# A flamingo block on one core: first layer norm folded into the q projection, 64-row products spread over four quarters of the array, and a new order of each engine's work in the attention stage

### What does this kernel compute?

```python
x = x + tanh(g_xattn[0]) * xattn(_layernorm(x), ctx_1024, ...)
x = x + tanh(g_ffn[0]) * moe(_layernorm(x), ...)

def xattn(emb, context, Wq, Wk, Wv, Wu, bu, qn_w, qn_b, kn_w, kn_b):
    q, k, v = emb @ Wq.T, context @ Wk.T, context @ Wv.T      # [B, S, 1024], split in 16 heads of 64
    q, k = layernorm_per_head(q, qn_w, qn_b), layernorm_per_head(k, kn_w, kn_b)
    attn = softmax(q @ k.T / sqrt(64))                        # per sequence and head, 64 x 64
    return (attn @ v) @ Wu.T + bu
```

### What does the change do?

The inputs x and the context come in a second copy with features on the partitions, in chunks of four tiles, so the two input transposes, the first norm's scaling of x and its power go. The mean of the first norm is taken out of the q weights by a product with a centring matrix, done once; its variance enters through a larger epsilon of the q norm (the token's variance plus 1e-5, times 1e-5). The inverse root is a logarithm and an exponential on ScalarE and one Newton step of four small instructions on GpSimd. The low parts of the inputs and the addition of the output bias move from VectorE to GpSimd. Tanh moves to the beginning, and a table set is loaded by hand behind it. Scores now cycle through all four combinations of row half and column half of the array, in one loop over both sequences; probabilities times values alternates the row half from one product to the next. All five engines' orders within a step are written anew, with work for tiles s-3 to s+3 in one step; the q squares, for example, are taken two tiles ahead. The mixture of experts is as before, but for where some of its buffers lie.

```diff
+            for n, src in enumerate((g_xattn, g_ffn)):
+                sc.dma_start(gates[:, n:n + 1], src.rearrange("(a n) -> a n", a=1).partition_broadcast(P).rearrange("p a n -> p (a n)")).then_inc(gates_in, 16)
+            sc.wait_ge(gates_in, 32)
+            nc.scalar.activation(tg[:, :], gates[:, :], ACT.Tanh).then_inc(tanh_ready, 1)
+            sc.preload_act_table_set("natural_log_exp_and_others")
+            for n, (ready, count) in ((2, (w_in[2], 16)), (0, (w_centred, 2)), (1, (w_centred, 3))):
...
+            def high_part(t):
+                if has(t):
+                    tokens, loaded = token_columns(t)
+                    sc.wait_ge(c_loaded[t // CK % 2], loaded)
+                    if t >= 2:
+                        sc.wait_ge(v_done[0], t - 1)
+                    nc.scalar.activation(xc_hi[:, t % 2, :, :], tokens, ACT.Copy).then_inc(xhi_ready, 1)
+            def square(n, j, t):
+                if has(t):
+                    sc.wait_ge(proj_done[n][j], t + 1)
+                    if t >= 1:
+                        sc.wait_ge(ss_ready[n], t)
+                    nc.scalar.activation(sq[:, n, j * 512:j * 512 + 512], ps[2 * n + j][:, :],
+                                         ACT.Square, scale=HD ** -0.5).then_inc(sq_ready[n][j], 1)
+            def log_variance(n, t):
+                if has(t):
+                    sc.wait_ge(ss_ready[n], t + 1)
+                    if n == 0:
+                        sc.wait_ge(epsq_ready, t + 1)
+                    nc.scalar.activation(ln_var[:, n, :], ss[:, n, :], ACT.Ln, bias=eps_of(n, t)).then_inc(ln_done[n], 1)
+            def inverse_root(n, t):
+                if has(t):
+                    sc.wait_ge(ln_done[n], t + 1)
+                    if t >= 1:
+                        sc.wait_ge(rstd_ready[n], t)
+                    nc.scalar.activation(root[:, n, :], ln_var[:, n, :], ACT.Exp, scale=-0.5).then_inc(root_ready[n], 1)
...
+            def step(s):
+                if s == 1:
+                    load_experts()
+                transposed(0, 0, s)
+                values(0, s)
+                square(1, 1, s + 1)
+                transposed(1, 0, s)
+                transposed(1, 1, s)
+                square(1, 0, s + 1)
+                probabilities(0, s - 1)
+                probabilities(1, s - 1)
+                expert_weights(s + 2)
+                square(0, 0, s + 2)
+                log_variance(1, s + 1)
+                inverse_root(1, s + 1)
+                outputs(1, s - 1)
+                outputs(0, s - 1)
+                square(0, 1, s + 2)
+                transposed(0, 1, s + 1)
+                high_part(s + 3)
+                exponential(s)
+                log_variance(0, s + 2)
+                values(1, s + 1)
+                inverse_root(0, s + 2)
...
+            def token_eps(t):
+                if has(t):
+                    gp_.wait_ge(mv_ready, t + 1)
+                    if t >= 4:
+                        gp_.wait_ge(rstd_ready[0], t - 3)
+                    nc.gpsimd.tensor_scalar(eps_of(0, t), mv[:, t % 2, 1:2], LN_EPS, LN_EPS, ALU.add, ALU.mult).then_inc(epsq_ready, 1)
+            def low_part(t):
+                if has(t):
+                    gp_.wait_ge(xhi_ready, t + 1)
+                    nc.gpsimd.tensor_tensor(xc_lo[:, t % 2, :, :], token_columns(t)[0], xc_hi[:, t % 2, :, :].bitcast(F32),
+                                            ALU.subtract).then_inc(xlo_ready, 1)
+            def variance(n, t):
+                if has(t):
+                    gp_.wait_ge(ss_ready[n], t + 1)
+                    if n == 0:
+                        gp_.wait_ge(epsq_ready, t + 1)
+                    nc.gpsimd.tensor_scalar(var_eps[:, n, :], ss[:, n, :], eps_of(n, t), None, ALU.add).then_inc(nw_step[n], 1)
+            def newton_step(n, t):
+                if has(t):
+                    gp_.wait_ge(root_ready[n], t + 1)
+                    nc.gpsimd.tensor_tensor(newton[:, n, :], root[:, n, :], root[:, n, :], ALU.mult).then_inc(nw_step[n], 1)
+                    gp_.wait_ge(nw_step[n], 4 * t + 2)
+                    nc.gpsimd.tensor_tensor(newton[:, n, :], newton[:, n, :], var_eps[:, n, :], ALU.mult).then_inc(nw_step[n], 1)
+                    gp_.wait_ge(nw_step[n], 4 * t + 3)
+                    nc.gpsimd.tensor_scalar(newton[:, n, :], newton[:, n, :], -0.5, 1.5, ALU.mult, ALU.add).then_inc(nw_step[n], 1)
+                    gp_.wait_ge(nw_step[n], 4 * t + 4)
+                    if t >= 1:
+                        gp_.wait_ge(n_ready[n][0], t)
+                        gp_.wait_ge(n_ready[n][1], t)
+                    nc.gpsimd.tensor_tensor(rstd[:, n, :], root[:, n, :], newton[:, n, :], ALU.mult).then_inc(rstd_ready[n], 1)
+            def normalise_rows(t):
+                if has(t):
+                    gp_.wait_ge(rinv_ready, t + 1)
                     pv = prob[:, :, :, :].rearrange("p a b n -> p (a b) n")
                     nc.gpsimd.tensor_tensor(pv, pv, rinv[:, :].unsqueeze(2).to_broadcast([P, 2 * PAIRS, S]), ALU.mult).then_inc(p_ready, 1)
...
+            def output_bias(t):
+                if has(t):
+                    gp_.wait_ge(tgbu_ready, 1)
+                    gp_.wait_ge(bn_done, t + 1)
+                    nc.gpsimd.tensor_tensor(x_res[:, t, :], x_res[:, t, :], tgbu[:, :], ALU.add).then_inc(xp_ready, 1)
...
+            def step(s):
+                variance(0, s)
+                newton_step(0, s)
+                normalise_rows(s - 2)
+                output_bias(s + 1)
+                variance(1, s)
+                newton_step(1, s)
+                expert_weights(s - 3)
+                second_rstd(s - 3)
+                token_eps(s + 1)
+                low_part(s + 2)
...
+            def residual(t):
+                if has(t):
+                    ve.wait_ge(y_done, t + 1)
+                    ve.wait_ge(xp_ready, t + 1)
+                    nc.vector.scalar_tensor_tensor(x_res[:, t, :], ps[7][:, 0:D], tg[:, 0:1], x_res[:, t, :], ALU.mult, ALU.add).then_inc(y_read, 1)
...
+            def step(s):
+                residual(s - 2)
+                token_statistics(s + 3)
+                scale(0, 0, s + 1)
+                scale(0, 1, s + 1)
+                sum_squares(1, s + 1)
+                second_statistics(s - 2)
+                maximum(1, s)
+                maximum(0, s)
+                less_maximum_of(1, s)
+                less_maximum_of(0, s)
+                sum_squares(0, s + 2)
+                scale(1, 1, s + 1)
+                scale(1, 0, s + 1)
+                row_sums(s)
+                row_inverses(s)
...
+            pe.wait_ge(centre_ready, 1)
+            pe.wait_ge(w_in[0], 16)
+            for j in range(2):
+                nc.tensor.matmul(ps[j][:, :], centre[:, :], w_raw[:, 0, j * 512:(j + 1) * 512], start=True, stop=True).then_inc(wc_done, 1)
...
+            def project_qk(n, j, t):
+                if has(t):
+                    if t == 0:
+                        pe.wait_ge(w_ready, n + 1)
+                    pe.wait_ge(xlo_ready, t + 1)
+                    if t >= 1:
+                        pe.wait_ge(n_ready[n][j], t)
+                    project(ps[2 * n + j][:, :], t, n, n, j).then_inc(proj_done[n][j], 1)
+            def project_v(j, t):
+                if has(t):
+                    if t == 0:
                         pe.wait_ge(wv_ready, 1)
+                    else:
+                        pe.wait_ge(sub_ready[j], t)
+                    project(ps[4 + j][:, :], t, 1, 2, j).then_inc(v_done[j], 1)
+            def transpose_qk(n, j, t, bank_free):
+                if has(t):
+                    bank_free(j, t)
+                    pe.wait_ge(n_ready[n][j], t + 1)
+                    for a in range(4):
+                        c0 = (4 * j + a) * P
+                        last = nc.tensor.transpose(ps[6 + j][:, a * P:(a + 1) * P], qk_n[:, n, c0:c0 + P], ident[:, :])
+                    last.then_inc(t_done[n][j], 1)
...
+            def scores(t):
+                if has(t):
+                    for j in range(2):
+                        pe.wait_ge(v_ready[j], t + 1)
+                    for n in range(2):
+                        for j in range(2):
+                            pe.wait_ge(T_ready[n][j], t + 1)
+                    for a in range(PAIRS // 2):
+                        for b in range(2):
+                            for j in range(2):
+                                for h in range(2):
+                                    rows = slice(h * HD, (h + 1) * HD)
+                                    outs = slice((h ^ j) * HD, ((h ^ j) + 1) * HD)
+                                    last = nc.tensor.matmul(ps[4 + j][outs, (2 * a + b) * S:(2 * a + b + 1) * S],
+                                                            qk_T[rows, 0, 2 * a + j, b * S:(b + 1) * S],
+                                                            qk_T[rows, 1, 2 * a + j, b * S:(b + 1) * S], start=True, stop=True)
```

(151 more changed lines are left out.)

400 lines of the change are left out of this document (149 added, 251 removed).

### What did one profiled run look like?

The page is one execution under the profiler, slowest core; times in us unless marked ns, Lnnn a source line. Parts: engine busy times, 40 slices in busy tenths (PEclk is TensorE's granted clock), DMA queues, the critical chain, the costliest instruction groups (busy, mean ns, idle before and its releaser), DMA issues.

```text
span 810.8 us, 20629 instructions
## 1 busy us (share of the span) xinstructions
PE 681.3 (84%) x7762; PEld 599.5 (74%) x7762; DVE 544.4 (67%) x1315; ACT 435.0 (54%) x835; POOL 469.3 (58%) x487
## 2 busy tenths in 40 slices
PE   1778999999999999999999976877672699999960
PEld 1567888888888888888888765767562599999860
DVE  5656887888888888888888845666455244444426
ACT  2545767676666666676767642443240354445425
POOL 4564777777767676777777633345446155545540
PEclk9999999999999999999999995978886799999995
DMA  5152000000000000000000004001105222222229
GB/s 184 48 176 69 5 8 5 9 6 5 8 6 8 6 8 5 8 6 8 5 5 2 3 2 72 27 31 39 36 30 89 57 76 73 74 63 76 70 63 292
DMA packets 43854, 35.75 MB, mean 44 GB/s; under 512 B 5376, under 2 KB 37904, under 8 KB 43760
## 3 DMA queue, kind: packets, MB, share of 16 engines
q1 hardware_dynamic: 34912, 19.33, 9.0%
q0 software_dynamic: 4720, 9.89, 3.9%
q10 hardware_dynamic: 4128, 5.25, 2.4%
HBM read 21.04 MB, written 13.42 MB: 42 GB/s over the span
## 4 chain that ended last, share of the span: by engine, by line
PE 64%; DVE 11%; ACT 9%; issue 4%; another core or an unknown queue 4%; POOL 3%; DMA 2%; ACTq 1%; SPq 1%; DVEq 0%; POOLq 0%
PE ps L972 8%; PE ps L1076 8%; PE ps L922 8%; PE ps L893 7%; PE ps L876 5%; PE ps L878 5%; PE ps L877 5%; PE ps L985 4%; ACT spo L382 4%; PE ps L956 4%; ACT prob L389 4%; PE ps L1062 3%; PE ps L1064 3%; PE ps L1063 2%
## 5 line engine op out<-in xcount | busy, mean ns | idle before, releaser
L510 POOL TENSOR_TENSOR rstd<-var_eps,expo 128x16 f32<-128x16 f32 x64 | 186.3, 2911 | 5.0
L358 ACT ACTIVATE qk_T<-ps,lnw 128x512 f32<-128x512 f32 x128 | 96.5, 785 | 59.5 <-PE ps L893 59.3
L553 POOL DMA_INDIRECT results<-spo,xs_ix x78 | 75.2, 964 | 82.0 <-DVE spo L856 67.0
L536 POOL DMA_INDIRECT routed<-w_raw,slot x64 | 62.0, 969 | 69.4 <-issue 51.7
L441 ACT ACTIVATE qk_T<-ps,b_cols 128x256 f32<-128x256 f32 x156 | 61.5, 475 | 70.5 <-PE ps L1064 69.8
L876 PE MATMUL ps<-w_hi,xc_hi 128*128 128x512 f32 x192 | 91.9, 479 | 1.2 <-DVE prob L643 1.2
L664 DVE TENSOR_TENSOR wide<-ps,rstd 128x512 f32<-128x512 f32 x128 | 84.5, 683 | 8.9 <-POOL rstd L510 8.9
L893 PE MATMUL ps<-ident,wide 128*128 128x128 f32 x512 | 74.4, 279 | 12.5 <-DVE xc_lo L580 12.0
L508 POOL TENSOR_TENSOR var_eps<-ss,eps 128x16 f32<-128x16 f32 x64 | 14.0, 219 | 117.6 <-DVE ss L630 117.6
L630 DVE TENSOR_REDUCE ss<-wide 128x16 f32<-128x1024 f32 x64 | 77.4, 1210 | 4.5 <-ACT wide L366 3.3
L893 PEld LDWEIGHTS ps<-ident,wide 128*128 128x128 f32 x512 | 62.7, 145 | 23.0 <-issue 10.0
(11 more groups left out here) (169 smaller groups left out, 1524.6 us busy)
## 6 DMA issues: line engine op xcount, KB each, us to landing
v_sb<-routed SPq DMA_DIRECT2D x39, 129.0 KB
c_in<-in_ctx SPq DMA_DIRECT2D x32, 64.0 KB, 1.8
w_raw<-in_L_ffn_W ACTq DMA_DIRECT2D x1, 2048.0 KB, 8.5
wide<-results SPq DMA_DIRECT2D x8, 256.0 KB, 4.8
w_raw<-results SPq DMA_DIRECT2D x8, 256.0 KB, 4.8
out_x<-x_res SPq DMA_DIRECT2D x8, 256.0 KB, 4.1
results<-spo,xs_ix POOLq DMA_INDIRECT x78
routed<-w_raw,slot POOLq DMA_INDIRECT x64
```

The costliest lines, as they stand in the source:

```text
L358: nc.scalar.activation(qk_T[:, n, 4 * j:4 * j + 4, :].rearrange("p a n -> p (a n)"), ps[6 + j][:, :], ACT.Identity, bias=lnw[:, 2 * n + 1: ...
L510: nc.gpsimd.tensor_tensor(rstd[:, n, :], var_eps[:, n, :], expo[:, n, :], ALU.pow).then_inc(rstd_ready, 1)
L553: gp_.indirect_dma_start(out=results[:, :], out_offset=bass.IndirectOffsetOnAxis(ap=xs_ix[:, b4, a:a + 1], axis=0), in_=yb[:, b4, a, :], i ...
```

### How fast was the old version?

| | |
|---|---|
| median of three runs | 818.26 us (815.65 to 818.64) |
| the profiled execution | 812.57 us, span 810.8 us |
| busy over the span | PE 84%, DVE 67%, POOL 58%, ACT 54% |
| window 40 to 340 us, busy of 300 us | DVE 242.49, ACT 196.18, POOL 208.41 us |
| the power on 128x16 (line 510) | 2911 ns each, two per step |
| an elementwise 128x16 instruction on GpSimd (line 508) | 219 ns each |
| low part of a tile's inputs on VectorE (line 580), 128x256 | 421 ns each |
| residual addition on VectorE (line 605), 128x128 | 794 ns each |
| y_tmp on VectorE (line 588), copy of the statistics (line 613), normalised x (line 618) | 341, 168, 346 ns each |
| ScalarE in one step: qk_T, squares, prob_T, o_T, v_sb (halves of 128x512) | 785, 609, 618, 592, 603 ns each |

### What was predicted before the run?

TensorE was taken to bound the 32 attention steps. Savings of 0.6 (idle time), 0.2 (input transposes) and 0.9 us (products) made 1.7 us a step, 54 us over 32 steps: 764 us predicted from 818, between 728 and 794.

### What happened to the run time?

The edit saved 6.6% of the run time.

The changed kernel takes 764.81 us (762.57 to 767.42), the kernel before beside it 818.45 us: a ratio of 0.934, 95% interval 0.9301 to 0.938, so 53.6 us less. The profiled execution has a span of 760.8 us against 810.8.

A forecast was written before the change was run, and what follows sets the result against it.

The forecast's parts named there:

- 32 attention steps, bound by TensorE: Attention stage: steps make up some 444 of 818 us; TensorE is busy 13.25 us of a 13.87 us step.
- 1.7 us less a step: Attention step: idle time 0.6, input transposes 0.2 and products 0.9 us go, from 13.87 to about 12.2 us.
- The term that was mis-sized: Scores and probabilities times values: 22 to 24 ns an instruction, 2.16 + 1.7 falling to about 3.0 us, gaining 0.9 us.
- the way to 728 us: Larger gain: products at half their time, a step near 11 us and the kernel near 728 us; no separate chance given.
- The step that failed: TensorE's idle time, mostly waiting for the attention output, nearly vanishes with deeper look-ahead: about 0.6 us a step.
- the 0.2 us that the forecast gave to these transposes: TensorE's queue: the two input transposes go, 0.11 us each, 0.2 us a step.
- VectorE at 9.7 us a step: VectorE's load falls from about 11.2 to about 9.6 us a step (0.42 + 0.35 + 0.17 and some 0.8 go).
- ScalarE at 10.0: ScalarE's load rises from about 9.1 to about 10 us a step with four small instructions more, staying below TensorE.
- The way to the slower side: Fixed orders and shared PSUM banks make TensorE wait in a ring through ScalarE: step 14.2, kernel 829 us; slower, chance 0.05.

### Why the prediction came out near, and which of its steps missed

The forecast was 764 us and the time is 764.81. In the main the mechanism was right: 32 attention steps, bound by TensorE, and shorter by what leaves its queue. But that the two numbers agree to 1 us is luck. The forecast was 1.7 us less a step and the traces show 2.10, which over 32 steps is 13 us more; the start of the stage took back 8.4 us of it and the row blocks of the expert stage about 5, and the forecast had neither.

**The main cause: 64x64 products that run in four quarters of the array at once.** In steady steps the scores went from 2.16 to 1.09 us (34 to 17 ns an instruction), probabilities times values from about 1.75 to 0.93 (27 to 15 ns). With the old quarters put back into the changed kernel a step took 13.41 us instead of 11.77, and the kernel had a ratio of 0.9935 to the kernel before, where the change has 0.934. So 1.64 of the 2.10 us that a step lost are the quarters', given the new order. The Trainium skill's page "TensorEngine Tiling (Array Packing)", section "Key Properties", says that different tiles can load weights and multiply in parallel, and its section "64×64 Mode (4 tiles)" lists the four pairs of input and output halves; the traces agree: where a loop used two of those pairs, using all four about halved its time.

**The term that was mis-sized.** The forecast took the two groups of products down to about 3.0 us (22 to 24 ns an instruction), a gain of 0.9 us a step, and put half the time down only as the way to 728 us. They measured 2.02 us, a gain of 1.9: using four quarters for two halved the spacing. The estimate had no row behind it; the two old loops, 34 and 27 ns, both used two quarters and couldn't tell.

**The step that failed.** The forecast had TensorE's idle time of 0.6 us a step nearly vanish by the deeper look-ahead, for a gain of 0.6 us. Most of that was never there to be won: the 0.6 us came from a window that holds a pause at its beginning. In regular steps, from 100 to 400 us, TensorE was idle for 0.28 us a step before and for 0.52 after. The stretch that the forecast named, 310.98 to 313.06 us, was filled but for 0.26 us by a v product and the two input transposes; so the 0.2 us that the forecast gave to these transposes could be won only together with that wait. The old wait, for ScalarE's copies and exponential ahead of the output projection, did go, and a new one came. In ScalarE's new order the high part of tile s+3 stands ahead of the exponential of tile s and waits for a v product, 24.7 us in 25 steps; the exponential, a logarithm, a root and the copy of the transposed q queue behind it, and the transposes of k wait for that copy. With those two neighbours exchanged a step took 11.06 us instead of 11.77, TensorE was busy for 297 of 300 us, and the kernel had a ratio of 0.913 instead of 0.934. So the place of one 0.4 us instruction cost about 0.7 us a step in spite of the deep look-ahead. The Trainium skill's page "TensorEngine Tiling (Array Packing)", section "PSUM Bottleneck", warns that faster products can make the copies out of PSUM the next limit; here ScalarE is busy for 10.0 of 11.77 us, and it was its order and not yet its load that held TensorE.

**The term that was missing.** In the changed kernel all expert loads are issued in one step on ScalarE's queue, and one issue holds that engine for 11.76 us, where it was 5.52 in the kernel before, which issues them in two steps. The first two steps lie 16.8 us above two plain ones, before 8.4. With half of the loads issued a step later the hold was 5.25 us, but nothing measurable was gained (a ratio to the kernel before of 0.9306 against 0.934, intervals overlapping): a wait of 4.40 us for the first expert weights came to light, and the second hold still stopped the step. So the loss is real, and no more than a part of it comes from that one issue; where the rest comes from stays open. Also open is why the 39 row blocks took 146.4 us in the changed kernel's profile, against 141.3 before.

**What held as forecast.** VectorE at 9.7 us a step (forecast 9.6) and ScalarE at 10.0 (forecast 10); and TensorE's queue as what sets the step. VectorE's number is in part an accident: the terms that the forecast took from 11.2 us leave 9.5, and regular steps held 11.7 us before, not 11.2. The way to the slower side was a ring through ScalarE; that ring is there, but it costs only 0.7 us a step.

**The order matters more than a sum of terms shows.** The new order and all that came with it, but with the old quarters, gained 0.46 us a step. The quarters alone, in the old order, made the kernel 1.8% slower (a step of 14.35 us): the joined scores left TensorE waiting for VectorE's maximum and subtraction, and the joined products of probabilities and values left it waiting for ScalarE's copies. With only the products of probabilities and values in four quarters the kernel took 819.3 us against 819.24 and gained nothing. With both groups in four quarters and one v product moved behind them, into the wait for VectorE, the kernel came out even with the kernel before (ratio 1.0004), since TensorE then waited in turn on VectorE's sums and low part. Neither half is worth its share alone: -0.46 and +0.48 us a step apart, -2.10 together. How much of what the new order does is the order itself, and how much the work that left VectorE (11.7 to 9.7 us a step) and the transposes that left TensorE, no run separates.

### What carries over to other kernels?

Products that fill a quarter of the array should cycle through all four combinations of row half and column half. (In this kernel two row halves that share output rows write to different banks; no run here tries it otherwise.) Then check what was running beside them, since a shorter group of products can uncover waits that it used to hide. In a full pipeline look in each in-order queue for an instruction that waits on another engine and stands ahead of one that is ready: exchanging two lines was worth 2% here, and the row that pointed to it said that ScalarE waited 1.0 us a step for TensorE at one copy, with the exponential behind it.

### What did the hardware show that was not expected?

- 64 fp32 instructions of 64x64 by 64 start 15 to 17 ns apart in four quarters, while each record still lasts about 220 ns: the duration of a record does not give the rate.
- One DMA issue of 256 KB held ScalarE's queue for 11.76 us in the changed kernel, where a 2 MB load and others were issued right before it in the same step (11.0 and 12.8 us in two further kernels with that order), and for 5.3 to 5.9 us in the five kernels that issue the first of these loads a step or more earlier. The Trainium skill's page "DMA: Bandwidth & Descriptors", section "Issuing engines are not separate DMA queues", calls the sequencer's time for an issue usually small relative to the transfer; here it was most of the 15.8 us to landing.
